# Per-block weight loads, a deeper gather ring with short fills, and a last layer moved behind the expert blocks

### What does this kernel compute?

```python
# layer 0, expert chosen per sample
h = gelu(x @ Wi[e] + bi[e]); r = h @ Wo[e] + bo[e] + x
x = layernorm(r) * gamma[e] + beta[e]
# layer 1, two of eight experts chosen per token
h = (layernorm(x) * ln_g + ln_b); h = instance_norm_over_tokens(h) * gamma(subject) + beta(subject)
gates, idx = top_k(softmax(h @ router_w), 2); gates /= gates.sum()
y = sum_k gates[k] * (relu(h @ exp_w1[idx[k]] + exp_b1[idx[k]]) @ exp_w2[idx[k]] + exp_b2[idx[k]])
x = x + y
# layer 2: rotation of channel pairs by theta and phi of the sample
# layer 3, adapter chosen per sample
a = gelu(x @ down_W.T + down_b); a = a @ expert_W[d].T + expert_b[d] + domain_emb[d]
out = layernorm(a @ up_W.T + up_b + x) * ln_gamma + ln_beta
```

### Which lines change?

- The ring of gathered blocks has 16 places in place of 5. Behind each gather from the third of a half on, GpSimd fills a tile of 1x256 that nobody reads and waits for that fill.
- GpSimd issues all gathers of the second half in a row; the 16 fetches of the first half (units 0 and 1) come behind them, each with such a fill, and not between them.
- The table of first weights in SBUF is gone. SP loads each block's first weights from DRAM into a ring of 6, five blocks ahead, in turn with the stores of the blocks. VectorE no longer copies them.
- Units 0 and 1 of the last layer run behind the loop of blocks on all engines, in the order shown.
- The first half's block experts and sources are computed before the statistics of the last group of layer 0.

```diff
-    RING, YRING, TRING, WRING = 5, 4, 3, 3
-    WARM_START, WARM_ROUTE, WARM_BLOCKS, WARM_L3 = 1, 0, 0, 0
+    RING, YRING, TRING, WRING = 16, 4, 3, 6
+    WARM_START = 1
...
+        rest = sb("rest", [1, 256])
...
-        w1 = sb("w1", [P, E1, FF])
...
             for i in range(E1):
-                sp.dma_start(w1[:, i, :], exp_w1[i]).then_inc(l_w1, 16)
-                sp.dma_start(w2[:, i], exp_w2[i].rearrange("(c p) d -> p c d", p=P)).then_inc(l_w1, 16)
+                sp.dma_start(w2[:, i], exp_w2[i].rearrange("(c p) d -> p c d", p=P)).then_inc(l_w2, 16)
             sp.dma_start(b2_tab[:], exp_b2.rearrange("(o e) d -> o e d", o=1).to_broadcast([P, E1, D]))\
-                .then_inc(l_w1, 16)
+                .then_inc(l_w2, 16)
             sp.wait_ge(v_bias, 1)
             sp.dma_start(m3[A:A + 1, :, :], bias3[:]).then_inc(l_m3, 16)
 
-            for n in range(NBLK):
+            def load_w1(n):
+                e = sp.value_load(exp_i[0:1, n:n + 1], min_val=0, max_val=E1 - 1)
+                if n >= WRING:
+                    sp.wait_ge(p_u, n - WRING + 1)
+                sp.dma_start(w1_now[:, n % WRING, :], exp_w1[bass.ds(e, 1)].rearrange("o d f -> d (o f)"))\
+                    .then_inc(l_w1[n % WRING], 16)
+
+            def store_y(n):
                 sp.wait_ge(v_y, n + 1)
                 m = n % BL
                 sp.dma_start(y_dram[n // BL][m * P:(m + 1) * P], y_blk[:, n % YRING, :]).then_inc(st_y[n % YRING], 16)
+
+            sp.wait_ge(v_exp, 1)
+            for n in range(WRING - 1):
+                load_w1(n)
+            for k in range(NBLK):
+                if k + WRING - 1 == BL:
+                    sp.wait_ge(v_exp, 2)
+                if k >= 1:
+                    store_y(k - 1)
+                if k + WRING - 1 < NBLK:
+                    load_w1(k + WRING - 1)
+            store_y(NBLK - 1)
...
                 g_.indirect_dma_start(got[:, n % RING, :], None, h_dram[n // BL],
                                       bass.IndirectOffsetOnAxis(ap=src_i[:, n:n + 1], axis=0))\
                     .then_inc(gat[n % RING], 16)
+                if n % BL >= 2:
+                    pause()
+
+            def pause():
+                ch.do(g_.memset(rest[:], 0.0))
+                ch.settle()
 
...
-                if n == 10:
+                if n == 9:
                     power(2, 2)
-                if n == 12:
+                if n == 11:
                     power(2, 3)
-            hot_tiles(1)
+                if n == 17:
+                    hot_tiles(1)
 
             pool.wait_ge(v_idx, 2)
             pool.wait_ge(st_h[2], 16)
             pool.wait_ge(st_h[3], 16)
-            for n in range(BL, BL + RING):
+            for n in range(BL, NBLK):
                 gather(n)
             stored(0)
-            first_half = rows_of(0) + rows_of(1)
-            for n in range(BL + RING, NBLK):
-                gather(n)
-                if n - BL - RING < len(first_half):
-                    fetch_row(*first_half[n - BL - RING])
-            power3(0)
-            power3(1)
+            for u in range(2):
+                for row_ in rows_of(u):
+                    fetch_row(*row_)
+                    pause()
             stored(1)
             fetch(2)
+            power3(0)
             for u in range(3, NU):
                 fetch(u)
-            for u in range(2, NU):
+            for u in range(1, NU):
                 power3(u)
...
-                if k == 35:
-                    evac_uT(0)
-                if k == 36:
-                    gelu3(0)
-                if k == 43:
-                    evac_uT(1)
-                if k == 44:
-                    gelu3(1)
-                if k == 45:
-                    norm3(0)
-            norm3(1)
-            for u in range(2, NU):
+            for u in range(NU):
                 evac_uT(u)
                 gelu3(u)
-            for u in range(2, NU):
+                if u == 1:
+                    norm3(0)
+            for u in range(1, NU):
                 norm3(u)
...
                 pe.wait_ge(a_gT, n + 1)
-                pe.wait_ge(v_w1, n + 1)
+                pe.wait_ge(l_w1[n % WRING], 16 * (n // WRING + 1))
                 if n >= 2:
...
-                if k == 35:
-                    pe.wait_ge(l_m3, 16)
-                    pe.wait_ge(v_rot, 1)
-                    pe.wait_ge(v_midx, 1)
-                    l3_T(0)
-                if k == 36:
-                    l3_down(0)
-                    l3_residual(0)
-                if k == 37:
-                    l3_up(0)
-                if k == 43:
-                    l3_T(1)
-                if k == 44:
-                    l3_down(1)
-                    l3_residual(1)
-                if k == 45:
-                    l3_up(1)
-            for u in range(2, NU):
+            pe.wait_ge(l_m3, 16)
+            pe.wait_ge(v_rot, 1)
+            pe.wait_ge(v_midx, 1)
+            for u in range(NU):
                 l3_T(u)
                 l3_down(u)
                 l3_residual(u)
...
-            expert = {}
-
-            def stage_w1(n):
-                expert[n] = dve.value_load(exp_i[0:1, n:n + 1], min_val=0, max_val=E1 - 1)
-                if n >= WRING:
-                    dve.wait_ge(p_u, n - WRING + 1)
-                v_.tensor_copy(w1_now[:, n % WRING, :],
-                               w1[:, bass.ds(expert[n], 1), :].rearrange("p o f -> p (o f)")).then_inc(v_w1, 1)
-
-            def add_b2(n):
+            def add_b2(n, e):
                 dve.wait_ge(p_y, n + 1)
                 if n >= YRING:
                     dve.wait_ge(st_y[n % YRING], 16 * (n // YRING))
                 v_.tensor_tensor(y_blk[:, n % YRING, :], y_bank(n),
-                                 b2_tab[:, bass.ds(expert.pop(n), 1), :].rearrange("p o d -> p (o d)"), ALU.add)\
+                                 b2_tab[:, bass.ds(e, 1), :].rearrange("p o d -> p (o d)"), ALU.add)\
                     .then_inc(v_y, 1)
 
             def combine(u, ks):
...
             sort_slots(0)
             hot_blocks(0)
             hot_slots(0, KT)
+            block_experts(0)
+            sources(0)
             l0_stats(3)
-            sources(0)
-            block_experts(0)
             l0_centre_scale(3)
-            dve.wait_ge(l_w1, 16 * (2 * E1 + 1))
+            dve.wait_ge(l_w2, 16 * (E1 + 1))
             dve.wait_ge(v_exp, 1)
-            for n in range(WRING - 1):
-                stage_w1(n)
-
+
+            def b2_of(n):
+                return dve.value_load(exp_i[0:1, n:n + 1], min_val=0, max_val=E1 - 1)
+
+            e = b2_of(0)
             for k in range(NBLK + 1):
-                if k + WRING - 1 == BL:
-                    dve.wait_ge(v_exp, 2)
-                if k + WRING - 1 < NBLK:
-                    stage_w1(k + WRING - 1)
                 if k >= 1:
-                    add_b2(k - 1)
+                    add_b2(k - 1, e)
+                    if k == BL:
+                        dve.wait_ge(v_exp, 2)
+                    if k < NBLK:
+                        e = b2_of(k)
                 if k == 0:
                     l1_stats(2)
                     l0_spread_shift(3)
...
                     rotations(4 * (k - 25), 4 * (k - 24))
                 if 29 <= k < 32:
                     down_rotated(k - 29)
-                if 33 <= k < 35:
-                    combine(0, range(2 * (k - 33), 2 * (k - 32)))
-                if k == 38:
-                    stats3(0)
-                if 41 <= k < 43:
-                    combine(1, range(2 * (k - 41), 2 * (k - 40)))
-                if k == 44:
-                    shift_of_norm3(0)
-                if k == 46:
-                    scale_shift3(0)
+            combine(0, unit(0))
+            stats3(0)
+            combine(1, unit(1))
+            shift_of_norm3(0)
+            scale_shift3(0)
             stats3(1)
-            shift_of_norm3(1)
-            scale_shift3(1)
             combine(2, unit(2))
             combine(3, unit(3))
             stats3(2)
             combine(4, unit(4))
             stats3(3)
             combine(5, unit(5))
+            shift_of_norm3(1)
+            scale_shift3(1)
             stats3(4)
             shift_of_norm3(2)
             scale_shift3(2)
```

More of the change, by code:

```diff
@@ L233, in conditional_layers_kernel @@
         l_rows3 = sem("l_rows3")
-        l_w1 = sem("l_w1")
+        l_w2 = sem("l_w2")
+        l_w1 = [sem(f"l_w1_{i}") for i in range(WRING)]
         l_w3 = sem("l_w3")
@@ L295, in conditional_layers_kernel @@
         a_gT = sem("a_gT")
-        v_w1 = sem("v_w1")
         p_u = sem("p_u")
@@ L864, in _ @@
                     last.then_inc(p_m3, 1)
-            pe.wait_ge(l_w1, 16 * (2 * E1 + 1))
+            pe.wait_ge(l_w2, 16 * (E1 + 1))
             pe.wait_ge(a_m3, 3)
-            keep_warm(WARM_ROUTE, up_bank(0), w1[:, 0, :])
             pe.wait_ge(v_bias, 1)
@@ L936, in _ @@
             pe.wait_ge(a_m3, 5)
```

(1 more changed line is left out.)

### What did one profiled run look like?

How to read it: one execution, slowest core, us unless ns; L and a number is a source line. 1 busy time by engine, 2 the same in 40 slices (tenths; PEclk the granted TensorE clock), 3 DMA queues, 4 the chain that set the end, 5 groups by cost and what they waited for, 6 DMA issues and landing times.

```text
span 232.7 us, 5465 instructions
## 1 busy us (share of the span) xinstructions
PE 183.4 (79%) x1356; PEld 162.3 (70%) x1356; DVE 122.0 (52%) x545; ACT 116.0 (50%) x367; POOL 107.4 (46%) x122
## 2 busy tenths in 40 slices
PE   3799979999347998989799988889999970088830
PEld 2699969889137897888698977778889960045520
DVE  5403379997980767446865445535235315333351
ACT  3153696566304465767776655446447642021231
POOL 4110543550186548424307177777775005777410
PEclk9999999999555999999999999999999995555555
DMA  6899999999011122332302122233224102322011
GB/s 193 260 297 301 313 336 312 308 351 340 25 32 47 51 58 61 93 98 51 56 25 73 52 72 71 73 86 78 71 66 74 37 12 68 90 56 56 12 49 45
DMA packets 35001, 27.63 MB, mean 119 GB/s; under 512 B 3873, under 2 KB 30395, under 8 KB 34971
## 3 DMA queue, kind: packets, MB, share of 16 engines
q1 hardware_dynamic: 27947, 19.36, 28.1%
q0 software_dynamic: 2496, 5.12, 9.8%
q10 hardware_dynamic: 4528, 2.81, 4.0%
HBM read 22.15 MB, written 5.11 MB: 117 GB/s over the span
## 4 chain that ended last, share of the span: by engine, by line
PE 33%; POOL 19%; issue 18%; DVE 15%; DMA 7%; ACT 4%; DVEq 1%; ACTq 1%; SPq 1%; POOLq 0%
PE bank L724 29%; POOL w_place L461 7%; POOL got L450 7%; POOL rstd L428 3%; DMA got<-h_rows,src_i 3%; DVE st L1074 2%; DMA w_place<-in_l_wo 2%; DVE hot_in L1223 1%; DVE z L1126 1%; DVE y_blk L1306 1%; PE bank L903 1%; DMA w_place<-slot_rows,slot_i 1%; ACT hid L645 1%; ACT zg L668 1%; DMA slot_rows<-y_blk 1%
## 5 line engine op out<-in xcount | busy, mean ns | idle before, releaser
L645 ACT ACTIVATE hid<-bank,small 128x128 f32<-128x128 f32 x184 | 52.6, 370 | 39.0 <-PE bank L724 38.3
L450 POOL DMA_INDIRECT got<-h_rows,src_i x46 | 44.4, 965 | 38.4 <-PE bank L875 12.1
L724 PE MATMUL bank<-gotT,w_now 128*128 128x128 f32 x368 | 52.5, 287 | 6.1 <-ACT gotT L635 2.9
L724 PEld LDWEIGHTS bank<-gotT,w_now 128*128 128x128 f32 x368 | 46.2, 197 | 11.3 <-issue 6.5
L724 PE MATMUL bank<-w,hid 128*128 x368 | 50.6, 281 | 3.0 <-ACT gotT L635 2.3
L724 PEld LDWEIGHTS bank<-w,hid 128*128 128x128 f32 x368 | 45.6, 195 | 4.6 <-issue 4.3
L461 POOL DMA_INDIRECT w_place<-slot_rows,slot_i x32 | 31.9, 996 | 9.6 <-issue 9.6
L1306 DVE TENSOR_TENSOR y_blk<-bank,b_tab 128x128 f32<-128x128 f32 x46 | 13.3, 290 | 43.4 <-PE bank L724 43.1
L1299 DVE COPY w_now<-w 128x512 f32 x46 | 20.7, 450 | 16.9 <-issue 11.5
L586 ACT ACTIVATE act<-bank,small 128x128 f32<-128x128 f32 x64 | 18.3, 371 | 17.6 <-PE bank L724 17.5
L428 POOL TENSOR_TENSOR rstd<-veps,minus_half 128x4 f32<-128x4 f32 x12 | 12.6, 1050 | 22.6 <-DVE veps L1083 11.8
(11 more groups left out here) (193 smaller groups left out, 243.5 us busy)
## 6 DMA issues: line engine op xcount, KB each, us to landing
w_place<-in_l_wi SPq DMA_DIRECT2D x16, 256.0 KB, 4.7
w_place<-in_l_wo SPq DMA_DIRECT2D x16, 256.0 KB, 5.4
w<-in_exp_w SPq DMA_DIRECT2D x16, 256.0 KB, 6.0
slot_rows<-y_blk SPq DMA_DIRECT2D x46, 64.0 KB
rows<-in_l_rows SPq DMA_DIRECT2D x16, 128.0 KB, 5.2
x_sb<-in_x ACTq DMA_DIRECT2D x4, 256.0 KB, 4.7
h_rows<-h_row ACTq DMA_DIRECT2D x4, 256.0 KB, 4.5
got<-h_rows,src_i POOLq DMA_INDIRECT x46
```

The lines of the kernel that those rows point to most:

```text
L450: g_.indirect_dma_start(got[:, n % RING, :], None, h_dram[n // BL], bass.IndirectOffsetOnAxis(ap=src_i[:, n:n + 1], axis=0))\
L645: last = a_.activation(hid[:, n % 2, c, :], up_bank(n)[:, c * P:(c + 1) * P], ACT.Relu, bias=cols[:, bass.ds(e * FC + (R_B1 + c), 1)])
L724: return t_.matmul(out_, lhsT, rhs, start=start, stop=stop)
```

### What were the times without the change?

| | before |
|---|---|
| time, median of 3 (lowest to highest) | 234.68 us (234.43 to 236.06) |
| time of the profiled execution | 234.47 us |
| its span | 232.7 us |
| TensorE busy | 183.4 us (79%) |
| VectorE busy | 122.0 us (52%) |
| ScalarE busy | 116.0 us (50%) |
| GpSimd busy | 107.4 us (46%) |
| 46 gathers (L450), mean of one | 0.965 us |
| 32 fetches (L461), mean of one | 0.996 us |
| 46 copies of first weights (L1299), mean of one | 0.45 us |
| combining one sample (L1315, L1323) | two instructions of 0.3 us |
| four transposes of unit 1 at 181.74 us; 6 of its 8 up products at 187.93 us | 0.60 us; 0.93 us |

### What did the forecast say?

TensorE's last layer and GpSimd's gathers and fetches fill the second half; blocks end near 177 us, a 28 us tail reaches 205.5 against 208.3, a norm costs 1: net about 2 us off, 232.5 us, between 227 and 238.

### Did it help?

The edit cost 4.1% of the run time.

The change makes the kernel slower: 245.76 us (median of 10 runs, 243.95 to 247.08) against 235.92 us (10 runs) for the kernel before, a ratio of 1.0414 with a 95% interval of 1.0368 to 1.0459. The profiled execution took 244.62 us, with a span of 242.9 us; before it was 234.47 us and 232.7 us. Here and in the experiments a median is over all executions of a kernel and a ratio over those of its faster state alone, so the two need not agree to the last digit.

What follows compares the result with a forecast made beforehand.

Steps and rivals of the forecast that it cites:

- The blocks should end near 177 us: End of the block loop: last block's output, added at 191.6 us before, should come near 177 us.
- 8.4 us of last-layer work out of the blocks: TensorE, second half of blocks: eight samples' last layer leaves, about 4.2 us per four samples at full clock.
- about 5 us of pace from gathers without fetches: GpSimd, second half: gathers every 1.3 us or so without fetches between give back about 5 us over 18 blocks.
- The weights have five blocks of lead and I give them no cost: First-weight loads in the blocks: five blocks of lead, so no cost was counted.
- The ring of 16 and the copy that leaves VectorE give perhaps 1 us: Blocks: ring of 16 and 0.43 us of VectorE copy saved per block give perhaps 1 us.
- The tail of 28 us up to the third unit: Behind the blocks: combines, statistics and three units in a row take 28 us, third unit ending near 205.5 us.
- The first unit was put at 5 us: Tail behind the blocks: first last-layer unit takes 5 us, after a combine of 2.5 us.
- Combining four samples was put at 2.5 us: Tail behind the blocks: a combine of 2.5 us before the first unit and again before the second.
- The second unit took 8.1 us for 9: Tail behind the blocks: second unit forecast at 9 us at the half clock, twice a two-sample unit's steps.
- The second unit's norm costs about 1 us: After the third unit: second unit's norm, now in front of the last unit's residual, costs about 1 us.
- The case that the prediction named for a slower kernel: Tail: TensorE at half clock already in first unit, late norms queueing, 4 to 5 us more, 237 us; slower chance 0.24.
- the third unit ended at 214.6 us in place of 205.5: Tail: third unit forecast to end near 205.5 us, against 208.3 us before.

Runs made afterwards that it cites:

- the move alone: Kernel before with only units 0 and 1 of the last layer behind the blocks and first-half fetches behind all gathers, without fills: 237.14 us, 1.0078.
- copies from the table: Changed kernel with hot_tiles(1) back behind the gathers and first weights again from an SBUF table, copied by VectorE: 236.67 us, 1.0075.
- the change with the tile back: Changed kernel with hot_tiles(1) put back behind all gathers of the first half: 241.13 us, 1.0261.
- the weights part alone: Kernel before with only SP's weight loads, no table or copies, register read behind each addition, first-half experts and sources before the statistics: 240.3 us, 1.0147.
- the tile early alone: Kernel before with only hot_tiles(1) moved to behind gather 17 of the first half: 239.68 us, 1.0204.

### Why was the prediction wrong?

The prediction was 232.5 us, faster by 1.4%, with a range of 227 to 238 us; the kernel took 245.76 us, 4.1% more than before.

**The main cause.** Two small placements together cost 3.4 of the 4.1 points: with both put right the kernel took 236.9 us (ratio 1.0076). The large move costs the rest. hot_tiles(1), a tile for sorting the second half, was put behind gather 17 on GpSimd, whose queue is in order. VectorE writes its input only from 113.4 us on, so gathers 18 to 22 were issued from 115.0 us on, and TensorE waited 3.07 us for the rows of block 18 and then worked at a granted clock of 0.76 for some us. Put back behind the gathers, the changed kernel took 241.13 us (ratio 1.0261 in place of 1.0414); the same move of the tile alone in the kernel before cost 2.0% (239.68 us). The second placement is VectorE's read of the next block's expert into a register, 0.36 us behind every block's addition, ahead of the work that ScalarE and the second half's gathers wait for. Read ahead of the addition as well, the kernel took the 236.9 us. How the 3.4 points divide is less sure than their sum: the tile is 1.5 to 2.0 of them, the register load 1.1 to 1.9, by the ratios of kernels with and without the rest of the change. What is left is the cost of the move: alone in the kernel before it measured 237.14 us (1.0078).

**"The blocks should end near 177 us": this step failed.** They ended at 186.3 us. The two terms under it, 8.4 us of last-layer work out of the blocks and about 5 us of pace from gathers without fetches, were right in their sum of 13.4 us, which no run splits: with the move alone the last addition started 13.2 us sooner, at 178.2 us. What failed is that nothing was set against them: the waits in the middle of the blocks, 8.1 us of lateness up to block 21, stood in no term. The diff moved hot_tiles(1) in plain sight and the sum did not mention it. It could have been read from the timeline of the kernel before:

```profile
101.22 0.95 POOL L450 DMA_INDIRECT got<-h_rows,src_i  x1 [1.93 <-PE bank L875]
...
113.01 0.53 DVE L1216 TENSOR_TENSOR hot_tmp<-col_bf,blk_of_bf 128x368 bf16<-128x368 bf16 x1
113.63 1.03 POOL L442 TENSOR_TENSOR hot_blk<-hot_tmp,col_bf 128x368 bf16<-128x368 bf16 x1 [1.61 <-DVE hot_tmp L1216]
```

GpSimd reached that tile at 113.6 us, right after VectorE's hot_tmp, while gather 18 was issued at 101.2 us and gathers 19 to 22 up to 111.1 us. The tile put ahead of them waits for VectorE, and they wait with it.

**"The weights have five blocks of lead and I give them no cost": wrong in effect.** With the register read ahead the loads showed no cost: loads from DRAM (236.9 us) and copies from the table (236.67 us) came out alike. The cost sat in the place of a register load that came with them: 4.2 us by the medians (241.13 to 236.9), of which the traces show some 3 us growing over the blocks. The 0.43 us of copy taken from VectorE at each block gave nothing that shows. VectorE was busy 52% before and 43% after; what counts was the delay in front of the few instructions that others wait for.

**"The ring of 16 and the copy that leaves VectorE give perhaps 1 us": nothing that shows.** Up to block 15 the changed kernel was between 0.5 us early and 0.9 us late against the one before. With the ring and the fills, and the copies gone, the kernel with both placements put right had the ratio of the move alone, 1.0076 and 1.0078; a gain of 1 us lies within the intervals.

**The tail of 28 us up to the third unit: right in sum, not in its parts.** Measured 28.3 us (186.3 to 214.6). The first unit was put at 5 us and took 8.5 us (187.7 to 196.2), because TensorE had already fallen to its half clock: its two steps took 1.91 and 2.08 us, not 1.06 and 1.16. Combining four samples was put at 2.5 us; TensorE could start on the samples about 1.5 us after VectorE began combining, twice, though VectorE needed 2.2 us for all four. The second unit took 8.1 us for 9.

**"The second unit's norm costs about 1 us": mis-sized, it was 3.9 us.** From the third unit's up product to the end of the span it took 24.4 us before and 28.3 us after. The prediction put the cost where the norm delays the last unit's residual. TensorE does wait 1.93 us there, but the chain that ends last does not pass through that wait. It passes through ScalarE: the second unit's norm takes 1.46 us ahead of the third unit's, and then ScalarE stands for 2.38 us, while VectorE scales the second unit and takes the fifth unit's statistics before it gives the third unit's shift. That is 3.8 us; the kernel with the move alone shows the same, 1.46 and 2.37 us. With this term at 3.9 us in place of 1 and the blocks ending at 178.5 us in place of 177, the forecast of 232.5 us becomes 236.9 us, where the move alone measured 237.14 us.

**The case that the prediction named for a slower kernel** was the half clock in the first unit with late norms queueing, 237 us. Both came, and at most they account for the 0.8% of the move, not for the 4%. That case named nothing in the blocks, where most of the time went.

**Together:** the third unit ended at 214.6 us in place of 205.5, all of it from the blocks, and the rest took about 3 us longer than forecast. That is the 12 us between the span that the forecast implied (about 230.7, since a span is 1.8 us shorter than the time) and 242.9.

Three things stay open: what set off the low clock in layer 0 (0.50 from 36 to 38 us), which the profiled executions of two kernels show, the change with the tile back and the weights part alone, and the other eight do not; whether the register load's 4.2 us are all its own beside that; and how much the load traffic costs beside copies (0.9 points, intervals overlapping).

### What carries over to other kernels?

In an in-order queue, price every instruction that moves by two times: when its own input is ready, and when the instructions now behind it are needed; a 0.8 us tile ahead of five gathers cost 4.3 to 4.6 us. Read scalars into registers ahead of the wait that releases the step, not behind the instruction that others wait for: VectorE, busy 43% of the time, was still the one that others waited for. Work taken out of a full loop comes back at the price of a thin one, here at the half clock and in series: 13 us out of the blocks cost 15.5 us behind them.

### What was not expected of the hardware?

- A wait of 3.07 us on TensorE in the middle of the blocks was followed by a granted clock of 0.76 over 7 us, and one of 1.51 us by 0.66 over 5 us. With the tile early alone the wait was 3.71 us and the lateness grew by 5.0 us in one block.
- A register load on VectorE shows as no busy time at all, only as 0.36 us of "issue" before the next instruction. 46 of them are about 17 us together. The kernel before reads as many, ahead of its copies; moved behind the additions they cost 4.2 us by the medians.
- The 58 fills with their waits stretched the spacing of gathers from 1.25 to 1.52 us and cost nothing that shows, since gathers ran ahead of the blocks.
- Beside weight loads a gather can land later: from the start of the second half's first gather to its use it was 3.0 to 3.7 us in the six traces with loads, and TensorE waited for it in all six (0.28 to 1.51 us); before it was used at 3.0 us (122.49 to 125.52 us), without a wait.
